# A four-layer graph network on one core: the load's end reordered, later weights made in layer 1's first step, six updates added by GpSimd

### What does this kernel compute?

```python
deg = maximum((adj != 0).sum(-1), 1)
h = relu(layernorm(x));  x = x + leaky_relu(norm0(adj + I) @ concat(h[:2048] @ Wr, h[2048:] @ Wd) + b0)
h = relu(layernorm(x));  x = x + (norm1(adj) @ h) @ W1.T + b1
h = relu(layernorm(x));  x = x + tanh((norm2(adj + I) @ h) @ W2.T + b2)
h = relu(layernorm(x));  x = x + relu((norm3(adj + I) @ h + h) @ W3 + b3)
```

### Which lines change?

Five things are moved. At the end of the load the last row block's streamed sums (`stream(T - 1)`) and the transpose for the weights' maximum stand ahead of the last burst of partial sums, and the matmul with the maximum stands behind the first untransposition; the raw weights are loaded to another place, a row block earlier. VectorE takes the last partials behind the maximum. The halves of the later weights are made from a second load of them (`w_again`) in layer 1's first step, the high halves on ScalarE and the low halves on VectorE. The update of the chunks n = 0 to 5 is added to `x` by GpSimd, at the head of `rsqrt(n)`. In VectorE's loop over the pairs `fetch_pooled(3)` and `fetch_pooled(6)` stand ahead of `add_update(2 * b)`, and `t_upper(b)` stands ahead of `add_update(2 * b + 1)`.

```diff
+ADDED_BY_POOL = 6
...
-            first = (b + 1) * T_BYTES if b < NC else 4 * REGION + 2 * T_BYTES
+            first = (b + 1) * T_BYTES if b < NC - 1 else 4 * REGION + 2 * T_BYTES
...
+        w_again = field[:, SPARE:SPARE + 3 * KT * C * 4].bitcast(F32).rearrange("p (l k n) -> p l k n", l=3, k=KT)
...
-        w_raw = part(4 * CW, 3 * KT * C).rearrange("p (l k n) -> p l k n", l=3, k=KT)
+        w_raw = part(5 * CW, 3 * KT * C).rearrange("p (l k n) -> p l k n", l=3, k=KT)
...
-            sp.wait_ge(a8_made, 2 * T)
+            sp.wait_ge(a8_made, 2 * T - 1)
             for k, w in enumerate((w3, w2t, w1t)):
+                if k == 2:
+                    sp.wait_ge(partial_stored[0], 16 * ((len(stored) + 1) // 2))
                 sp.dma_start(w_raw[:, k], w.rearrange("(k p) n -> p k n", p=P)).then_inc(proj_in, 16)
...
+                    if i == 2 and s == 0:
+                        has_been_stored(sp, 4, 1)
+                        for k, w in enumerate((w3, w2t, w1t)):
+                            sp.dma_start(w_again[:, k], w.rearrange("(k p) n -> p k n", p=P)).then_inc(proj_in_again, 16)
...
             def rsqrt(n):
+                if n < ADDED_BY_POOL:
+                    s = n % 2
+                    pool.wait_ge(bent, n + 1)
+                    pool.wait_ge(x_in_sb[s], 16 * (n // 2 + 1))
+                    pool.tensor_tensor(x[:, s], update[:, :, :], x[:, s], ALU.add).then_inc(x_made, 1)
                 pool.wait_ge(var_made, n + 1)
                 pool.tensor_tensor(root[:, :], radicand[:, :], power[:, 0:CT], ALU.pow).then_inc(root_made, 1)
...
+            def stream(j):
+                pe.wait_ge(diag_added, j + 1)
+                for ch in range(STREAMED):
+                    for c in range(KT):
+                        last = pool_half(acc(ch)[c], ch, c, j, j == 0, j == T - 1)
+                last.then_inc(streamed, 1)
...
                     j = 2 * i + b
+                    if j == T - 1:
+                        break
...
-                    pe.wait_ge(diag_added, j + 1)
-                    for ch in range(STREAMED):
-                        for c in range(KT):
-                            last = pool_half(acc(ch)[c], ch, c, j, j == 0, j == T - 1)
-                    last.then_inc(streamed, 1)
+                    stream(j)
+                    if j == T - 2:
+                        stream(T - 1)
+                        pe.wait_ge(maxes_part_made, 2)
+                        nc.tensor.transpose(input_bank[0:4, 0:P], maxes_part[:, :], ident[:, :]).then_inc(maxes_turned, 1)
                     partial_burst(j, bursts[j])
                     if b == (i == 0) and i + 1 < T // 2:
                         input_product(i + 1)
-                    if j == T - 2:
-                        pe.wait_ge(maxes_part_made, 2)
-                        nc.tensor.transpose(input_bank[0:4, 0:P], maxes_part[:, :], ident[:, :]).then_inc(maxes_turned, 1)
-            pe.wait_ge(maxes_diag_made, 1)
-            nc.tensor.matmul(maxes_all[:, :], power[0:4, :], maxes_diag[0:4, :], start=True, stop=True).then_inc(maxes_made, 1)
+            partial_burst(T - 1, bursts[T - 1])
...
-            untransposed_behind = {(3, 12): 0, (3, 20): 1, (3, 30): 2}
+            untranspose(0)
+            pe.wait_ge(maxes_diag_made, 1)
+            nc.tensor.matmul(maxes_all[:, :], power[0:4, :], maxes_diag[0:4, :], start=True, stop=True).then_inc(maxes_made, 1)
+            untransposed_behind = {(3, 20): 1, (3, 30): 2}
...
+                if n == 0:
+                    pe.wait_ge(w_proj_made, 1)
...
-            pe.wait_ge(w_proj_made, 1)
             for layer in range(1, 4):
...
                 copy_sum(g_, 3)
+                if g_ == 0:
+                    act.wait_ge(proj_in_again, 16 * 3)
+                    act.wait_ge(w_unit_made, 1)
+                    act.wait_ge(partial_copied, len(UNITS))
+                    for l in range(3):
+                        nc.scalar.activation(w_proj[:, l, 0], w_again[:, l], ACT.Copy, scale=w_unit[:, 1, l:l + 1]) \
+                            .then_inc(w_proj_high, 1)
...
-            for j in (T - 2, T - 1):
-                for u in ended_in[j]:
-                    take_partial(u)
...
-            dve.wait_ge(proj_in, 16 * 3)
-            V.tensor_reduce(maxes_part[:, 0:3], w_raw.rearrange("p l k n -> p l (k n)"), AX.X, ALU.max,
-                            apply_absolute_value=True).then_inc(maxes_part_made, 1)
...
+            dve.wait_ge(proj_in, 16 * 3)
+            V.tensor_reduce(maxes_part[:, 0:3], w_raw.rearrange("p l k n -> p l (k n)"), AX.X, ALU.max,
+                            apply_absolute_value=True).then_inc(maxes_part_made, 1)
...
+            for j in (T - 2, T - 1):
+                for u in ended_in[j]:
+                    take_partial(u)
...
-                last = V.tensor_scalar(w_proj[:, l, 0], w_raw[:, l], w_unit[:, 1, l:l + 1], None, ALU.mult)
-            after(last)
-            for l in range(3):
-                last = V.scalar_tensor_tensor(w_proj[:, l, 1], w_raw[:, l], w_unit[:, 1, l:l + 1],
-                                              w_proj[:, l, 0], ALU.mult, ALU.subtract)
-            last.then_inc(w_proj_made, 1)
-            dve.wait_ge(w_proj_made, 1)
...
+            def weights_low():
+
+                for l in range(3):
+                    V.tensor_scalar(out_scale[:, 3 - l, :], out_scale[:, 3 - l, :], w_unit[:, 0, l:l + 1],
+                                    pooled_unit[:, 0:1], ALU.mult, ALU.mult)
+                for l in range(3):
+                    dve.wait_ge(w_proj_high, l + 1)
+                    last = V.scalar_tensor_tensor(w_proj[:, l, 1], w_again[:, l], w_unit[:, 1, l:l + 1],
+                                                  w_proj[:, l, 0], ALU.mult, ALU.subtract)
+                last.then_inc(w_proj_made, 1)
+                dve.wait_ge(w_proj_made, 1)
...
-                V.tensor_tensor(xs, update[:, :, :], xs, ALU.add).then_inc(x_made, 1)
+                if n >= ADDED_BY_POOL:
+                    V.tensor_tensor(xs, update[:, :, :], xs, ALU.add).then_inc(x_made, 1)
                 dve.wait_ge(x_made, n + 1)
                 moments(xs, CT)
...
                 scale(2 * b)
+                if b == 0:
+                    scales_of_roots()
                 if b > 0:
                     t_both(b - 1)
                 if b == 1:
                     fetch_pooled(4)
-                add_update(2 * b)
                 if b == 0:
                     fetch_pooled(3)
+                if b == 2:
+                    fetch_pooled(6)
+                add_update(2 * b)
                 scale(2 * b + 1)
                 norm_scales(2 * b)
-                if b == 2:
-                    fetch_pooled(6)
+                t_upper(b)
                 add_update(2 * b + 1)
-                t_upper(b)
                 norm_scales(2 * b + 1)
...
                         conv(i, 6)
+                    if g_ == 0:
+                        weights_low()
```

More of the change, by code:

```diff
@@ L302, in build @@
         pooled_unit_made = sem("pooled_unit_made")
+        w_unit_made = sem("w_unit_made")
+        w_proj_high = sem("w_proj_high")
         w_proj_made = sem("w_proj_made")
+        proj_in_again = sem("proj_in_again")
         acc_done = sem("acc_done")
@@ L431, in load_slab @@
                     sp.wait_ge(t_lo, 6 * NC)
+                    sp.wait_ge(w_proj_made, 1)
                 elif m < SLOTS:
@@ L1218, in _, with scales_of_roots @@
             V.reciprocal(pooled_unit[:, 1:2], pooled_unit[:, 0:1]).then_inc(pooled_unit_made, 1)
[L1219 to L1222, removed]
-            for l in range(3):
-                V.tensor_scalar(out_scale[:, 3 - l, :], out_scale[:, 3 - l, :], w_unit[:, 0, l:l + 1],
-                                pooled_unit[:, 0:1], ALU.mult, ALU.mult)
-                last = V.tensor_scalar(w_proj[:, l, 0], w_raw[:, l], w_unit[:, 1, l:l + 1], None, ALU.mult)
-            after(last)
-            for l in range(3):
-                last = V.scalar_tensor_tensor(w_proj[:, l, 1], w_raw[:, l], w_unit[:, 1, l:l + 1],
-                                              w_proj[:, l, 0], ALU.mult, ALU.subtract)
-            last.then_inc(w_proj_made, 1)
-            dve.wait_ge(w_proj_made, 1)
-            dve.wait_ge(bias_in, 16 * 4)
+            V.reciprocal(w_unit[:, 1, :], w_unit[:, 0, :]).then_inc(w_unit_made, 1)
+            dve.wait_ge(bias_in, 16 * 4)
+            def scales_of_roots():
+                dve.wait_ge(dinv_made, 1)
+                V.tensor_scalar(out_scale[:, 1, :], dinv[:, :], UNSCALE, None, ALU.mult)
+                after(V.tensor_scalar(g_scale[:, 1, :], dinv[:, :], G_SCALE, None, ALU.mult))
+            def weights_low():
[8 more added lines that the diff above has]
+                dve.wait_ge(w_proj_made, 1)
             def scale(n):
@@ L1239, in scale @@
                 dve.wait_ge(y_done, n + 1)
-                if layer == 3:
+                if layer == 3 or 0 < n <= ADDED_BY_POOL:
```

(4 more changed lines are left out.)

### Where does the old version spend its time?

How to read it: one execution, slowest core, us unless ns; L and a number is a source line. 1 busy time by engine, 2 the same in 40 slices (tenths; PEclk the granted TensorE clock), 3 DMA queues, 4 the chain that set the end, 5 groups by cost and what they waited for, 6 DMA issues and landing times.

```text
span 955.5 us, 11832 instructions
## 1 busy us (share of the span) xinstructions
PE 919.7 (96%) x4678; PEld 462.8 (48%) x4678; DVE 507.6 (53%) x1065; ACT 312.6 (33%) x420; POOL 140.9 (15%) x175
## 2 busy tenths in 40 slices
PE   3899999989989999999999999999999999999997
PEld 1455545544444454554545454554545454554544
DVE  4554444446899767585746347273646441222315
ACT  5776677732544213130212214141313310100101
POOL 2112222123232101010111022122100000000000
PEclk9899999999999999999999999999999999999999
DMA  9999999965764775644363276465554385465521
GB/s 370 384 371 375 384 349 404 372 191 214 293 221 166 276 307 189 238 169 176 110 242 111 88 309 219 166 228 203 191 206 154 129 356 198 176 220 180 165 96 45
DMA packets 65655, 220.71 MB, mean 231 GB/s; under 512 B 4416, under 2 KB 43072, under 8 KB 44096
## 3 DMA queue, kind: packets, MB, share of 16 engines
q1 hardware_dynamic: 56480, 182.73, 52.5%
q0 software_dynamic: 5312, 33.56, 8.9%
q10 hardware_dynamic: 3808, 3.67, 1.2%
HBM read 163.32 MB, written 56.62 MB: 230 GB/s over the span
## 4 chain that ended last, share of the span: by engine, by line
PE 68%; DMA 17%; DVE 6%; ACT 5%; issue 2%; SPq 1%; POOL 1%; ACTq 0%; DVEq 0%
PE bank L835 57%; DMA arena<-in_adj 15%; PE bank L785 6%; ACT field L919 4%; PE bank L678 3%; DMA x_between_layers<-arena 1%; DVE arena L1245 1%; DVE stats L1067 1%; PE bank L852 1%; DVE arena L1261 1%; DMA field<-s_slabs 1%; ACT arena L968 1%; DVE field L1293 0%; DMA arena<-in_x 0%; DVE arena L1314 0%
## 5 line engine op out<-in xcount | busy, mean ns | idle before, releaser
L835 PE MATMUL bank<-field 128*128 128x512 fp8e4 x2688 | 586.1, 379 | 1.1 <-DVE field L1297 0.6
L835 PEld LDWEIGHTS bank<-field 128*128 128x128 f16 x2688 | 262.8, 98 | 312.1 <-DVE field L1297 1.1
L678 PE MATMUL bank<-field 128*128 128x512 fp8e4 x1024 | 232.7, 385 | 1.1 <-DVE field L1114 1.1
L678 PEld LDWEIGHTS bank<-field 128*128 128x128 f16 x1024 | 101.5, 99 | 117.9 <-issue 6.8
L919 ACT ACTIVATE field<-arena,tiny 128x2048 fp8e4<-128x2048 f32 x64 | 128.1, 2001 | 51.9 <-DMA arena<-in_adj 51.7
L1344 DVE TENSOR_TENSOR arena<-bank,arena 128x512 f32<-128x512 f32 x48 | 33.0, 690 | 185.7 <-PE bank L835 125.6
L1010 ACT ACTIVATE arena<-arena,pooled_unit 128x512 f16<-128x512 f32 x47 | 32.6, 718 | 175.2 <-DVE arena L1344 113.5
L1002 ACT COPY arena<-bank 128x512 f32<-128x512 f32 x36 | 20.5, 586 | 207.3 <-PE bank L835 207.3
L968 ACT ACTIVATE arena<-arena,ln_bias,ln_scale 128x256 f32<-128x256 f32 x96 | 49.8, 589 | 68.6 <-DVE ln_bias L1273 68.6
L1349 DVE SCALAR_TENSOR_TENSOR arena<-arena,pooled_unit 128x512 f16<-128x512 f32 x47 | 34.2, 750 | 63.1 <-ACT arena L1010 63.1
L785 PE MATMUL bank<-slots,arena 128*128 128x256 f16 x576 | 67.0, 273 | 0.7 <-DVE arena L1451 0.7
(11 more groups left out here) (113 smaller groups left out, 531.0 us busy)
## 6 DMA issues: line engine op xcount, KB each, us to landing
arena<-in_adj SPq DMA_DIRECT2D x64, 1024.0 KB, 7.1
field<-s_slabs SPq DMA_DIRECT2D x60, 1024.0 KB, 5.0
s_slabs<-field POOLq DMA_DIRECT2D x24, 1024.0 KB, 4.9
x_between_layers<-arena SPq DMA_DIRECT2D x24, 512.0 KB, 3.3
arena<-x_between_layers SPq DMA_DIRECT2D x24, 512.0 KB, 5.0
arena<-in_x SPq DMA_DIRECT2D x8, 512.0 KB, 4.5
s_slabs<-field SPq DMA_DIRECT2D x4, 1024.0 KB, 6.4
raw_blocks<-field SPq DMA_DIRECT2D x4, 1024.0 KB, 8.9
```

The lines of the kernel that those rows point to most:

```text
L678: done = nc.tensor.matmul(bank_[:, :], g[:, j, s, c * P:(c + 1) * P], columns(ch, j), start=(first and s == 0), stop=(last and s == 1))
L835: done = nc.tensor.matmul(bank[BANK_OF[k]][:, :], t_at(layer, b)[:, T_PLACE[k], q, h, :], rhs[:, CHUNKS[layer - 1][b] * CT + q, :], start= ...
```

### What were the times without the change?

| what | us |
|---|---|
| median of 3 runs (lowest, highest) | 955.91 (955.3, 958.52) |
| the profiled execution, its own time | 957.34 |
| its span in the profile | 955.5 |
| TensorE busy | 919.7 (96%) |
| VectorE busy | 507.6 (53%) |
| ScalarE busy | 312.6 (33%) |
| GpSimd busy | 140.9 (15%) |
| L1261, VectorE's add of the update, mean of 24 | 1.24 |
| L968, ScalarE's normalisation of a quarter chunk, mean of 96 | 0.59 |
| L595, GpSimd's root, mean of 24 | 1.50 |

### What was expected?

TensorE was taken to bound the kernel, 919.7 of 955.5 us busy. Head start gains 1 us, second pair loses 4, net 3, lower clock 1 more: given as 955.9 + 3.6, near 959.5 us, range 952.5 to 964.

### What happened to the run time?

The edit cost 1.6% of the run time.

The changed kernel took 973.5 us (median of 4 runs, 970.09 to 977.6), the kernel before beside it 957.21 us. The ratio is 1.0162, with a 95% interval of 1.0131 to 1.0193: slower by about 15.5 us by the ratio, 16.3 us between the medians. The forecast was 959.5 us, with a range that ended at 964. Two of the four runs took 970.09 and 970.28 us, the other two 976.73 and 977.6 us; the trace is of one of the first two, and no trace shows what the other two add.

What follows compares the result with a forecast made beforehand.

Steps and rivals of the forecast that it cites:

- TensorE is bound from the restart on, and only what lies before it counts.: Whole kernel: from 320.25 us on TensorE hardly waits, so time can be won only before that point.
- The load end frees about 5 us of TensorE's work.: End of the load: without the first wait, its slow stretch and a 0.9 us wait, about 5 us of work come earlier.
- The head start is mostly lost, as the fetch of chunk 3 stands ahead of the first moments; about 1 us is left.: VectorE's chain before the restart: the fetch waits for chunk 3's sums, leaving about 1 us gained.
- GpSimd's third add waits behind a DMA issue and a diagonal removal, 3.5 to 4.5 us.: Second pair: GpSimd's add of chunk 2, estimated at 2.2 us, queues behind other work and lengthens VectorE's chain 3.5 to 4.5 us.
- The upper tiles make VectorE wait about 2 us per pair, and the saved adds return about this much.: VectorE's pair loop: upper T tiles wait about 2 us per pair for ScalarE's normalisation, root uncovered; saved adds return about this.
- The saved adds return 1.2 us each.: VectorE before the restart: each add moved to GpSimd saves VectorE 1.2 us, offsetting the upper T tiles' waits.
- The longer idle time ahead of the restart lowers the clock there, 1 us more.: TensorE ahead of the restart: longer idle time lowers its clock and adds 1 us.
- The later weights cost nothing.: Step 0, where the later weights are made: VectorE is idle for 3.6 us there, so they cost nothing.
- 4 us less 1 us and 1 us for the clock: Sum before the restart: 4 us lost on the second pair, 1 us gained by the head start, 1 us for lower clock.

### Why the prediction missed

The main cause of the slowdown is the new order of VectorE's loop over the pairs, more than GpSimd's adds. With everything but the adds the kernel takes 967.29 us, and 952.66 us with the loop's order put back as well: some 15 us, or 13.6 us in the traces. Of these, 9.4 us come from making the upper `T` tiles ahead of the second add and moments, and 4.1 us from the fetches moved ahead. The adds bring another 5.0 us within that order, and the reordered load end with the later weights takes 5.7 us off. The sum, 13.6 + 5.0 - 5.7 = 12.9 us, is the shift of TensorE's restart, from 320.25 to 333.13 us, and the difference of the two profiled executions (970.28 and 957.34 us). The timed runs differ by some 15.5 us; where the other 2.6 us come from is open.

The shares depend on what is put in first. Added alone to the kernel before, the six adds cost 8.4 us of trace (967.48 us, 1.0095), and then 10.2 us would be left to the order, an estimate from 12.9 + 5.7 - 8.4 that takes the load end's gain as the same in both. Either way the order costs more than the adds, and together they are not the sum of what each costs alone.

- *TensorE is bound from the restart on, and only what lies before it counts.* Right: behind the restart both kernels take 635 us.
- *The load end frees about 5 us of TensorE's work.* Right: with the load end and the weights of the change alone the kernel is at 0.9943 of the time before, 5.7 us of trace, and the fetch of chunk 3 starts 5.8 us earlier.
- *The head start is mostly lost, as the fetch of chunk 3 stands ahead of the first moments; about 1 us is left.* Right: added alone to the kernel with the new load end, the moved fetches bring the time back to 1.0002 of before, and in the trace leave 1.6 of 5.7 us. VectorE waits 12.5 us for chunk 3 with nothing done, where in the old order it adds and takes moments first and waits 8.1 us.
- *GpSimd's third add waits behind a DMA issue and a diagonal removal, 3.5 to 4.5 us.* Right: VectorE idles 4.94 us for it where its own add took 1.21 us, 3.7 us net. The add of 128x1024 float32, estimated at 2.2 us, takes 2.35 us. But the forecast had already set off VectorE's own add of this chunk here, and counted it once more among the six savings that were to pay for the next step.
- *The upper tiles make VectorE wait about 2 us per pair, and the saved adds return about this much.* This step failed. The wait has the size that was named, 7.3 us over three pairs, and the root that the tiles had covered comes on top, 3.4 us more of waiting (4.3 against 0.9). Alone, this move costs 9.4 us. The old order was a good one: ScalarE's normalisation (2.07 us) ran under the second add and moments, and GpSimd's root under the upper tiles. The new one exposes both, in each of the three pairs. The root was named, but never given a price, and the whole was set against a saving and dropped.
- *The saved adds return 1.2 us each.* Wrong as well. Beside three of the six adds an operation of VectorE with two inputs stands still until the add is done; against the kernel with the adds on VectorE these stalls cost 7.2 us, as much as the six adds had taken (7.3 us). Six additions on GpSimd that nobody waits for, put into that kernel, lengthen the stretch up to the restart by 8.1 us in the one trace taken. The trace of before had such a pair already: a normalisation scale of 1.12 us beside a diagonal removal, where it takes 0.15 us alone.
- *The longer idle time ahead of the restart lowers the clock there, 1 us more.* The clock fell, but it cost nothing. TensorE idled 8.9 and 9.5 us at the fetches and then ran at a mean granted clock of 0.78 from 311.6 to 321 us, where eight transposes took 1.97 instead of 1.04 us. The restart was set by VectorE all the same, which waited for none of this, and behind it 118 matmuls take 25.64 us in both traces.
- *The later weights cost nothing.* Right: no wait of TensorE names them, and the kernel that has them with the load end is the fastest of those run.

The forecast added 3.6 us to the time before; its terms, 4 us less 1 us and 1 us for the clock, make 4.0 us, and the slip changes nothing. What it lacked were the 9.4 us of the upper tiles, which it put at nothing net, and the 7.2 us of stalls, which it did not have.

The page "SBUF — State Buffer" of the Trainium skill, section "Who interferes with whom", says that VectorE and GpSimd share one pair of ports, held as an exclusive lock, and that a VectorE instruction with two inputs in SBUF contends with a GpSimd instruction that reads it. The trace agrees: in the changed kernel an operation with two inputs that takes 0.16 us alone took 3.29 us and ended 0.03 us behind the add, and in the kernel with the idle adds the aggregation of the statistics, with one input, took its usual 0.38 us for four beside an add. The "GPSIMD Engine Reference" of the Trainium skill, section "Elementwise — side-by-side cycle accounting", has GpSimd's float32 add at 1.96 times VectorE's for 2048 elements; for 1024 elements it is 2.35 / 1.22 = 1.93 times here.

No run had GpSimd's third add ahead of the DMA issue in its queue, so how much of the 4.94 us that would save stays open.

### What carries over to other kernels?

When an engine's program order is changed, write down what each operation had been covering: a wait of zero in the trace before may be zero only because of the work that is moved away. Sum the exposed latencies one by one before setting them against savings. Before work is given to GpSimd, look at what VectorE has to do meanwhile: here three of six additions met an operation of VectorE that stood still until they were done, and these stalls (7.2 us) took back the whole saving (7.3 us). A bundle of changes should be timed in parts: here the reordered load end and the later weights alone are 0.6% faster than before, while the whole is 1.6% slower.

### What did the hardware show that was not expected?

- VectorE's operations on 128x4 elements took 3.29 and 3.31 us beside a GpSimd diagonal removal of 1.11 us and the add of 2.35 us behind it, 0.16 us alone. Even a diagonal removal of 1.10 us in fp8 by itself lengthens them to about 1 us.
- The hold also starts before the add: the `ln_bias` operation at 234.47 us came 0.15 us into the diagonal removal, which ended at 235.43 us, and was done only at 237.76 us, 0.03 us behind the add that followed at once. In both such cases VectorE did not get in between GpSimd's two operations.
- To have started first did not help: an operation of 128x512 elements that takes 0.68 us by itself started 0.39 us ahead of the add (277.30 against 277.69 us) and still ended 0.56 us behind it. The same came in the kernel with the adds alone (278.41 against 278.80 us, 3.31 us long).
- A `TENSOR_SCALAR` of 128x4, with one tensor input, was held as well: 1.40 us against 0.17 us, so a second input is not the only condition.
